# The context products of an attention block read the transposed probabilities query-outermost, tile-innermost

## What was changed

The moving operand of the context products is the same 512 columns of `prob_t`, read in another order: for each query the four tiles, 128 elements (512 bytes) apart. The context in PSUM then has its columns in that order, as the inverse row sums have, and DVE's product reads and writes contiguously. The order stays through the values product and the sum over the heads; ScalarE puts it back in the copy that begins the output projection, four times in the program.

```diff
@@ attend
                 for s in range(2):
                     last = pe.matmul(bank(7)[s * C:(s + 1) * C, :], m["c_now"][:, u, j, :],
-                                     m["prob_t"][:, u, s, j, :], start=(j == 0), stop=(j == TB - 1))
+                                     m["prob_t"][:, u, s, j, :].rearrange("p (t q) -> p q t", t=TB),
+                                     start=(j == 0), stop=(j == TB - 1))
@@ sum_of_heads
-                act.activation(m["o_now"][:, :], m["osum"][:, bass.ds(b * S, S)], ACT.Identity,
+                act.activation(m["o_now"][:, :].rearrange("p (t q) -> p t q", t=TB),
+                               m["osum"][:, bass.ds(b * S, S)].rearrange("p (q t) -> p t q", t=TB), ACT.Identity,
                                bias=m["bv_sum"][:, 0:1]).then_inc(o_now_done, 1)
@@ normalise
-                dve.tensor_tensor(m["ctx"][:, u, :].rearrange("p (t q) -> p t q", t=TB),
-                                  bank(7).rearrange("p (t q) -> p t q", t=TB),
-                                  m["inv_sum"][:, u, :].rearrange("p (q t) -> p t q", t=TB), ALU.mult).then_inc(ctx_done, 1)
+                dve.tensor_tensor(m["ctx"][:, u, :], bank(7), m["inv_sum"][:, u, :], ALU.mult).then_inc(ctx_done, 1)
```

## The program it belongs to

```python
q_c = x @ Wq_c.T + bq_c                        # x: layernorm of the input
q = (q_c @ Wq_up.T + bq_up).reshape(b, s, 32, 192).transpose(0, 2, 1, 3)
kv = x @ Wkv_c.T + bkv_c
kv_nope, kv_rope = kv[..., :64], kv[..., 64:]
...
scores = einsum('bhqd,bhkd->bhqk', q, k) / sqrt(192)
attn = softmax(scores)
o = einsum('bhqk,bhkv->bhqv', attn, v)
out = einsum('bhsv,Hv->bsH', o, Wo) + bo       # the heads are summed: Wo has 128 columns
...
x = x + layernorm(out)
x = x + layernorm(ffn(layernorm(x)))           # silu(x @ dq1.T) * (x @ dq2.T) @ dq3.T
```

## Baseline

| | |
|---|---|
| time, median of 3 | 1546.95 us (1545.5 to 1547.78) |
| the profiled execution's own time | 1546.77 us |
| its span | 1545.0 us |
| PE busy | 1501.0 us, 97% |
| weight loads of PE | 1094.4 us, 71% |
| DVE busy | 1189.5 us, 77% |
| ACT busy | 858.9 us, 56% |
| POOL busy | 463.4 us, 30% |
| chain that ended last | PE 92%, DVE 4%, DMA 2% |
| granted TensorE clock, mean | 0.988 of full speed |

### One profiled run, no edit

How to read it: one execution, slowest core, us unless ns; L and a number is a source line. 1 busy time by engine, 2 the same in 40 slices (tenths; PEclk the granted TensorE clock), 3 DMA queues, 4 the chain that set the end, 5 groups by cost and what they waited for, 6 DMA issues and landing times.

```text
span 1545.0 us, 29406 instructions
## 1 busy us (share of the span) xinstructions
PE 1501.0 (97%) x7572; PEld 1094.4 (71%) x7572; DVE 1189.5 (77%) x3031; ACT 858.9 (56%) x1950; POOL 463.4 (30%) x598
## 2 busy tenths in 40 slices
PE   6979999999999999999999999999979999999997
PEld 5856766767676676766767667676657888878886
DVE  6878989999899999989989899998864543434413
ACT  4456776767667676776767667676642432222211
POOL 0133444434344443444434344443410000000000
PEclk9989999999999999999999999999989999999999
DMA  8733232232322323232232322223322200010000
GB/s 276 250 108 86 65 91 71 75 87 65 96 66 77 85 67 95 65 86 76 72 90 65 93 69 81 81 65 97 97 84 77 82 31 25 0 54 0 28 1 27
DMA packets 110225, 119.91 MB, mean 78 GB/s; under 512 B 36976, under 2 KB 80112, under 8 KB 110192
## 3 DMA queue, kind: packets, MB, share of 16 engines
q1 hardware_dynamic: 109904, 118.71, 26.7%
q10 hardware_dynamic: 288, 0.79, 0.1%
HBM read 97.36 MB, written 22.02 MB: 77 GB/s over the span
## 4 chain that ended last, share of the span: by engine, by line
PE 92%; DVE 4%; DMA 2%; ACT 1%; SPq 1%; issue 0%; DVEq 0%; ACTq 0%
PE banks L394 17%; PE banks L396 16%; PE banks L395 16%; PE banks L497 14%; PE banks L483 14%; PE banks L506 3%; PE banks L472 2%; PE banks L475 2%; PE banks L474 2%; PE banks L476 2%; PE banks L473 2%; DMA x_all<-x_dram 1%; PE banks L528 1%; PE banks L518 1%; DVE w_pos L998 0%
## 5 line engine op out<-in xcount | busy, mean ns | idle before, releaser
L775 ACT ACTIVATE prob_t<-banks 128x512 f32<-128x512 f32 x512 | 305.7, 598 | 245.8 <-PE banks L483 245.8
L1232 DVE TENSOR_REDUCE negmax<-banks 128x1 f32<-128x512 f32 x512 | 349.8, 688 | 72.0 <-PE banks L396 66.5
L794 ACT ACTIVATE prob<-banks,negmax 128x512 f32<-128x512 f32 x512 | 353.1, 690 | 82.1 <-DVE negmax L1232 35.8
L893 POOL TENSOR_TENSOR w_neg<-below,w_neg 128x256 f32<-128x256 f32 x396 | 325.2, 821 | 130.2 <-DVE w_pos L998 97.1
L483 PE MATMUL banks<-ident,prob 128*128 128x128 f32 x2048 | 306.9, 272 | 2.7 <-ACT prob_t L775 2.7
L483 PEld LDWEIGHTS banks<-ident,prob 128*128 128x128 f32 x2048 | 255.2, 140 | 70.0 <-ACT prob L794 3.0
L394 PE MATMUL banks<-kv_lo,qe_hi 128*128 (+1 forms) x512 | 256.5, 501 | 1.1 <-DVE qe_lo L950 1.1
L497 PE MATMUL banks<-prob_t,c_now 128*64 128x512 f32 x1024 | 233.8, 598 | 0.0
L396 PE MATMUL banks<-kv_hi,qe_hi 128*128 (+1 forms) x512 | 201.0, 393 | 0.0
L395 PE MATMUL banks<-kv_hi,qe_lo 128*128 (+1 forms) x512 | 200.8, 392 | 0.0
L998 DVE TENSOR_TENSOR w_pos<-w_pos,above 128x256 f32<-128x256 f32 x462 | 195.2, 422 | 6.9
(11 more groups left out here) (123 smaller groups left out, 2196.9 us busy)
## 6 DMA issues: line engine op xcount, KB each, us to landing
m_now<-m_rows SPq DMA_DIRECT2D x64, 512.0 KB, 3.4
inv_sum<-inv_row SPq DMA_DIRECT2D x128, 128.0 KB, 3.0
w_in<-w_ffn_dram SPq DMA_DIRECT2D x66, 128.0 KB, 2.5
dq<-w_out SPq DMA_DIRECT2D x66, 128.0 KB, 2.4
m_rows<-m_st SPq DMA_DIRECT2D x16, 512.0 KB, 3.6
c_now<-c_rows SPq DMA_DIRECT2D x64, 128.0 KB, 3.6
dq_in<-dq SPq DMA_DIRECT2D x22, 256.0 KB, 2.7
wn_in<-wq_nope_dram SPq DMA_DIRECT2D x16, 256.0 KB, 3.4
```

The lines of the kernel that those rows point to most:

```text
L775: act.activation(m["prob_t"][:, u, s, :, t * P:(t + 1) * P], bank(4 + tau % 2).rearrange("p (j q) -> p j q", j=TB), ACT.Copy).then_inc(pro ...
L794: act.activation(m["prob"][:, tau, :], bank(tau % 4), ACT.Exp, bias=m["negmax"][:, tau:tau + 1], accum_out=m["rowsum"][:, u, tau:tau + 1]) ...
L893: pool.tensor_tensor(m["w_neg"][:, :], m["below"][:, i, :], m["minus1"][:, :] if i == 0 else m["w_neg"][:, :], ALU.add).then_inc(pool_step, 1)
L1232: dve.tensor_reduce(m["negmax"][:, tau:tau + 1], bank(tau % 4), AX_X, ALU.max, negate=True).then_inc(max_done, 1)
```

## Measured

Slower: a run takes 14.9% more time than it did.

The changed kernel takes 1776.66 us (median of 4 runs, 1774.35 to 1778.41) against 1546.59 us before: a ratio of 1.1488, 95% interval 1.1471 to 1.1505. It is 230 us slower. The ratios leave out one slow execution of the kernel before, 3067.91 us, which was taken beside the experiments.

The account below looks back on a forecast made before the run. The prediction took PE (TensorE) as the bound and counted only its stride, 3.0 us per pair of heads, 190 us over 64, with DVE and ScalarE at nothing: 1546.95 + 190 = 1737 us, range 1544 to 1800 us.

Parts of the forecast that it names:

- PE is the bound, so what its passes lose reaches the end in full: In each 16.00 us step PE is busy throughout; whatever the context products' 16 passes gain or lose counts 64 times.
- DVE's multiplication of the context gets 0.37 us shorter, which is worth nothing: DVE's context product, made contiguous, goes from 1.05 to 0.68 us, 24 us over 64, but off the path: counted 0.
- The reordering copy on ScalarE, now strided, counts as nothing: ScalarE's strided copy before the output projection occurs four times in all; its cost was taken as nothing.
- The stride on PE costs 8 x 0.37 = 3.0 us per step, one extra time for each of the eight pairs of passes: Context products on PE: 512-byte stride priced from DVE's 0.37 us per strided read, 190 us over 64 steps.
- the second estimate: Context products on PE: a halved stream would add 3.58 us per pair of heads, 229 us, thus 1776 us.
- The passes run two at a time, one for each head, and such a pair pays once: Context products on PE: 16 passes run two at a time on column halves, so 8 extra times of 0.37 us.
- The strongest way to the other side: PE's float32 passes, 0.43 us against fp32r's 0.23, may absorb the stride: time stays 1546.5 us; within 0.2% had chance 0.33.

## Afterwards

### Why the prediction was right

The main cause of the 230 us: the sixteen float32 passes of the context products, at which PE is the bound in every one of the 64 steps, take 7.21 us per step instead of 3.58 once their moving elements are read 512 bytes apart. That is 3.63 us x 64 = 232 us. The forecast was 1737 us with a range of 1544 to 1800; the kernel took 1776.66. That it lies inside the range says little, since the range reached from no change at all to beyond a doubled pass; what the prediction got right is the path and the direction, the latter with a chance of 0.63 against 0.33 for no change.

- **PE is the bound, so what its passes lose reaches the end in full.** Held. PE was busy for all 16.00 us of a step before and all 19.66 us after, and PE's busy time grew by 231.0 us while the span grew by 231.6.
- **DVE's multiplication of the context gets 0.37 us shorter, which is worth nothing.** Held. It went from 1.05 to 0.64 us, 0.41 less. With that half of the change alone the kernel took 1.0011 times the time before (0.9996 to 1.0026). PE picked the product up after the scores and transposes of its fixed order, not when DVE was done.
- **The reordering copy on ScalarE, now strided, counts as nothing.** Held: it grew from 711 to 1203 ns, 0.49 us, but four times only, so 2 us at most.
- **The stride on PE costs 8 x 0.37 = 3.0 us per step, one extra time for each of the eight pairs of passes.** This is the term that was mis-sized. The direction held, the size came out at 3.63 us, 0.45 per pair of passes, 40 us more over the program. The estimate borrowed the extra time that DVE paid for a strided read of 512 elements, and that another engine's price came within a fifth of PE's is not explained by any run, so it may be luck. What PE pays is a doubling of a float32 pass, and that stood in the prediction as the second estimate, 229 us and 1776 us, on which the measured time fell; nothing in the trace of before told between the two.
- **The passes run two at a time, one for each head, and such a pair pays once.** Held, and more: the pairing has no part in it. With the stride moved to the lone values product the kernel took 1601.93 us, and that product went from 0.86 to 1.74 us, 0.87 per pass against 0.90 per pair in the context products.
- **The strongest way to the other side, that float32 passes at half the pace of fp32r could absorb the stride.** It failed (and its 1546.5 us should have been the 1546.95 of the kernel before), and the other way round: float32 doubled, and fp32r moved little. With all five query products of each head strided, each took 0.27 to 0.28 us instead of 0.23. The slower stream was no sign of spare reads.

What in the stride costs is shown by four spacings of the same sixteen float32 passes: 512 bytes 7.21 us, 16 bytes 7.33, 8 bytes 3.75, contiguous 3.58. So the cost begins between 8 and 16 bytes and is no higher at 512. Nor is it the jump itself: in the values product, read in pairs of adjacent elements with 512 bytes between the pairs, two passes took 0.89 us against 0.86. The Trainium skill, in "Advanced Engine Details and Errata", section "Memory Cachelines", says that SBUF has cachelines of 16 bytes, that at least two hits on one are needed to absorb the latency of the memory, and that a different one at each access brings a penalty. The float32 passes here agree nearly: with two successive elements from each 16 bytes they took 3 to 5% more than contiguous (3.75 us against 3.58, 0.89 against 0.86), with one they took twice as long.

Open: why a spacing of 512 bytes between 4-byte elements doubles a float32 pass and adds only a fifth to an fp32r one. It isn't reading ahead behind contiguous neighbours, as five strided fp32r products in a row each took 0.27 to 0.28 us. It isn't one limit per element for both kinds either: the strided fp32r elements came in 0.53 ns each, the float32 ones in 1.7. No run tried fp32r with 16 bytes between elements.

### What to carry to other kernels

A stride has to be put somewhere when an operand comes back in another order; look for the engine that has slack at that point, in a step's busy times and in the chain of waits and not in the durations. Here 0.41 us of DVE time off the path was bought with 3.63 us of PE time on it. If a float32 matmul must read its moving operand out of order, let it read at least two elements of each 16 bytes one right after the other (3.75 instead of 7.2 us here).

### What was not expected of the hardware

- A strided float32 stream took twice its contiguous time (0.87 us instead of 0.43 per pass of 512 columns), a strided fp32r stream of the same 4-byte elements 0.27 to 0.28 us instead of 0.23.
- Sixteen bytes and 512 bytes between elements cost the same (7.33 and 7.21 us for the sixteen passes).
- The extra time for 512 elements at a step of 16 bytes or more came out within a fifth of each other on three engines: DVE 0.41 us, ScalarE 0.49 us, a float32 pass of PE 0.44 us. No run was made to say whether that has one reason.
